# Attention stage of a gated cross-attention kernel: normalisation in three pieces, other steps for transposes and layer norm

## The edit

The normalisation of a group was one call: transpose of the sums, reciprocal, transpose back and the product into `att`, all after the row maximum of one step (11 modulo 16). It becomes three calls at steps 11, 12 and 13 modulo 16, each behind that step's row maximum. The plan changes: x transposes go from steps 37, 39, 40, 41 to 30, 32, 34, 38; context transposes from 43, 44, 45 to 40, 42, 46; a v fill from 11, 13 to 8, 9; the others as shown. The fills' order, and so which two share a bank, follows from it: q3 (24, 25, 27), x0 (30), k3 (28, 29, 31), and c0 (40), c1 (42), q0 (41, 43, 44). Layer norm of the next batch runs at other steps.

```diff
--- before.py
+++ after.py
@@ -110,11 +110,11 @@
     HALVES = ((0, 0), (0, 2), (1, 0), (1, 2))
     assert T == 4 and HG == 4 and CT == 4 and CKT == 3
 
-    PLAN = [((0, 1, 3), "q", 1, 0), ((4, 5, 7), "k", 1, 0), ((11, 13), "v", 1, 0)]
+    PLAN = [((0, 1, 3), "q", 1, 0), ((4, 5, 7), "k", 1, 0), ((8, 9), "v", 1, 0)]
     PLAN += [((16, 17, 19), "q", 2, 0), ((20, 21, 23), "k", 2, 0), ((24, 25, 27), "q", 3, 0), ((28, 29, 31), "k", 3, 0)]
-    PLAN += [((32, 33), "v", 2, 0), ((35, 36), "v", 3, 0)]
-    PLAN += [((s,), "x", c, 1) for c, s in enumerate((37, 39, 40, 41))] + [((s,), "c", c, 1) for c, s in enumerate((43, 44, 45))]
-    PLAN += [((47, 48, 49), "q", 0, 1), ((51, 52, 53), "k", 0, 1), ((60, 61), "v", 0, 1)]
+    PLAN += [((s,), "x", c, 1) for c, s in enumerate((30, 32, 34, 38))]
+    PLAN += [((35, 36), "v", 2, 0), ((37, 39), "v", 3, 0)] + [((s,), "c", c, 1) for c, s in enumerate((40, 42, 46))]
+    PLAN += [((41, 43, 44), "q", 0, 1), ((48, 49, 51), "k", 0, 1), ((60, 61), "v", 0, 1)]
     HEAD = [("x", c) for c in range(CT)] + [("c", c) for c in range(CKT)] + [("q", 0), ("k", 0), ("v", 0)]
     later = [(tuple(b * BT + s for s in steps), kind, n, b + ahead) for b in range(B) for steps, kind, n, ahead in PLAN if b + ahead < B]
     later += [((g * GT + GT + 1,), "m", g, 0) for g in range(GROUPS)]
@@ -144,7 +144,7 @@
     def uses(g, slots):
         return g // slots + 1
 
-    LAST = TILES + TURN + WEIGH + NORM + 2
+    LAST = TILES + TURN + WEIGH + NORM + 4
 
     with ExitStack() as ctx:
         sb, ps, sem = make_pools(nc, ctx)
@@ -295,7 +295,7 @@
                     write_parts(i)
                 for i in read_at.get(s, []):
                     stack(i)
-                u = s - TURN - WEIGH - NORM - 1
+                u = s - TURN - WEIGH - NORM - 3
                 if u >= 0 and u % GT == GT - 1:
                     g = u // GT
                     sp.wait_ge(att_done, g + 1)
@@ -319,7 +319,7 @@
             pool.wait_ge(keep["made"], MADE)
             deviation(0)
             for s in range(LAST):
-                if s % BT == 16 and s // BT + 1 < B:
+                if s % BT == 10 and s // BT + 1 < B:
                     deviation(s // BT + 1)
                 u = s - TURN
                 if 0 <= u < TILES and u % HG == HG - 1:
@@ -546,13 +546,17 @@
                 dve.wait_ge(score_full, s + 1)
                 dve.tensor_reduce(top[g % 2][:, n:n + 1], score_bank[s % 2][:], AX_X, ALU.max).then_inc(top_done, 1)
 
-            def normalise(g):
+            def denominators(g):
                 dve.wait_ge(weighed, (g + 1) * T)
                 dve.transpose(sumT[:], sum_bank[:]).then_inc(norm, 1)
                 dve.wait_ge(norm, 3 * g + 1)
                 dve.reciprocal(rinv[:], sumT[:].rearrange("p (q d) -> p q d", d=D)[:, :, 0]).then_inc(norm, 1)
+
+            def turn_denominators(g):
                 dve.wait_ge(norm, 3 * g + 2)
                 dve.transpose(rinvT[:], rinv[:].unsqueeze(2).to_broadcast([P, S // D, D])).then_inc(norm, 1)
+
+            def normalise(g):
                 dve.wait_ge(norm, 3 * g + 3)
                 if g >= 2:
                     dve.wait_ge(att_out[g % 2], 16 * (g // 2))
@@ -580,7 +584,11 @@
                     row_max(s)
                 u = s - TURN - WEIGH - NORM
                 if 0 <= u < TILES and u % GT == GT - 1:
-                    normalise(u // GT)
+                    denominators(u // GT)
+                if 0 <= u - 1 < TILES and u % GT == 0:
+                    turn_denominators(u // GT - 1)
+                if 0 <= u - 2 < TILES and u % GT == 1:
+                    normalise(u // GT - 1)
                 for i in at_step.get(s if s < 0 else s - 1, []) if s else []:
                     if FILLS[i][1:] == ("q", 0, 0):
                         weights_low(2)
@@ -593,14 +601,14 @@
                         dve.tensor_tensor(nan_acc[:, b * CT:(b + 1) * CT], qsum[:], ksum[:], ALU.mult).then_inc(nan_sum, 1)
                 b, q = s // BT + 1, s % BT
                 if 0 <= s and b < B:
-                    if q in range(9, 9 + T):
-                        layernorm_stats(b, q - 9)
-                    if q == 14:
+                    if q in range(4, 4 + T):
+                        layernorm_stats(b, q - 4)
+                    if q == 9:
                         layernorm_sums(b)
-                    if q == 28:
+                    if q == 21:
                         layernorm_deviation(b)
-                    if q in range(29, 29 + T):
-                        layernorm(b, q - 29)
+                    if q in range(22, 22 + T):
+                        layernorm(b, q - 22)
 
 
 def projection(nc, keep, early, x, attn_dram, rows_dram):
```

## What the kernel has to compute

```python
def _layernorm(x, axis=-1, eps=1e-05):
    m = jnp.mean(x, axis=axis, keepdims=True)
    v = jnp.var(x, axis=axis, keepdims=True)
    return (x - m) / jnp.sqrt(v + eps)
...
q = (query @ Wq + bq).reshape(B, Nq, H, D).transpose(0, 2, 1, 3)
k = (key_value @ Wk + bk).reshape(B, Nkv, H, D).transpose(0, 2, 1, 3)
v = (key_value @ Wv + bv).reshape(B, Nkv, H, D).transpose(0, 2, 1, 3)
attn = jnp.einsum('bhqd,bhkd->bhqk', q, k) * scale
attn = jnp.clip(attn, -CLAMP, CLAMP)
attn = jax.nn.softmax(attn, axis=-1)
...
x = jnp.einsum('bhqk,bhkd->bqhd', attn, v).reshape(B, Nq, Cq)
...
x = x + jnp.tanh(g_xattn[0]) * _L0_xattn_ref(_layernorm(x, axis=-1), ctx_768, ...)
x = x + jnp.tanh(g_ffn[0]) * _L0_ffn_ref(_layernorm(x, axis=-1), ...)
```

## Where the time went without the edit

| what | value |
| --- | --- |
| median of 3 executions | 2049.9 us |
| the profiled execution's own time | 2054.1 us |
| its span | 2052.4 us |
| TensorE (PE) busy over the span | 1836.4 us (89%) |
| VectorE (DVE) busy | 1194.1 us (58%) |
| ScalarE (ACT) busy | 747.1 us (36%) |
| GpSimd (POOL) busy | 476.4 us (23%) |
| PE busy in the 110 us from 370 to 480 us | 105.21 us |
| DVE busy there | 73.78 us |
| ACT busy there | 51.42 us |
| mean granted TensorE clock | 0.954 |

### One profiled run, no edit

The page is one execution under the profiler, slowest core; times in us unless marked ns, Lnnn a source line. Parts: engine busy times, 40 slices in busy tenths (PEclk is TensorE's granted clock), DMA queues, the critical chain, the costliest instruction groups (busy, mean ns, idle before and its releaser), DMA issues. The chain is left out here.

```text
span 2052.4 us, 27135 instructions
## 1 busy us (share of the span) xinstructions
PE 1836.4 (89%) x10318; PEld 1360.4 (66%) x10318; DVE 1194.1 (58%) x2040; ACT 747.1 (36%) x1395; POOL 476.4 (23%) x295
## 2 busy tenths in 40 slices
PE   3899999999999999868983899989999999989897
PEld 3555555555555555236653798888887988877896
DVE  3767676767676766458964645545374545556421
ACT  2344444444444444422210433422242433333320
POOL 1133232323232322333421201212121203030001
PEclk9999999999999999979995899999999999999999
DMA  6444444444445434153314552423142324232200
GB/s 200 129 138 130 133 131 138 132 131 131 126 134 138 131 89 134 32 195 123 123 62 60 199 187 85 137 72 130 64 137 85 114 87 137 87 131 100 84 21 31
DMA packets 142203, 237.45 MB, mean 116 GB/s; under 512 B 33095, under 2 KB 37703, under 8 KB 142032
## 3 DMA queue, kind: packets, MB, share of 16 engines
q1 hardware_dynamic: 132176, 205.97, 33.4%
q0 software_dynamic: 9888, 29.48, 4.2%
HBM read 176.35 MB, written 71.63 MB: 121 GB/s over the span
## 5 line engine op out<-in xcount | busy, mean ns | idle before, releaser
L547 DVE TENSOR_REDUCE top<-score_bank 128x1 f32<-128x512 f32 x512 | 346.5, 687 | 271.9 <-PE score_bank L383 271.6
L483 ACT ACTIVATE prob<-turn_bank 128x512 f32<-128x512 f32 x512 | 299.6, 597 | 377.1 <-PE turn_bank L394 375.6
L314 POOL TENSOR_SCALAR prob<-prob 128x2048 f32<-128x2048 f32 x128 | 242.6, 1895 | 559.0 <-ACT prob L483 559.0
L1338 ACT ACTIVATE gel<-up_bank,b1s 128x384 f32<-128x384 f32 x256 | 149.1, 582 | 488.1 <-PE up_bank L1232 467.1
L383 PE MATMUL score_bank<-ks,qs 96*128 96x512 f32 x512 | 230.2, 451 | 38.2 <-DVE top L547 21.2
L1430 DVE CAST hh<-gel 128x768 fp32r<-128x768 f32 x128 | 71.7, 560 | 307.7 <-ACT gel L1338 306.5
L1232 PE MATMUL up_bank<-gTh,w1l 128*128 128x256 f32 (+1 forms) x1024 | 187.6, 306 | 41.9 <-issue 29.7
L383 PEld LDWEIGHTS score_bank<-ks,qs 96*128 96x128 f32 x512 | 97.6, 191 | 176.6 <-issue 103.5
L394 PE MATMUL turn_bank<-qs,ks 97*128 97x512 f32 x512 | 206.4, 405 | 6.8 <-DMA qs<-shift_dram 4.3
L1232 PEld LDWEIGHTS up_bank<-gTh,w1l 128*128 128x128 f32 x1024 | 158.7, 195 | 47.7 <-issue 32.3
L1232 PE MATMUL up_bank<-gTh,w1h 128*128 128x256 f32 (+1 forms) x1024 | 185.2, 304 | 2.2 <-issue 2.2
(11 more groups left out here) (197 smaller groups left out, 2594.9 us busy)
## 6 DMA issues: line engine op xcount, KB each, us to landing
w1s<-in_L_ffn_w SPq DMA_DIRECT2D x32, 1024.0 KB, 5.0
w2s<-in_L_ffn_w SPq DMA_DIRECT2D x32, 1024.0 KB, 5.2
qs<-parts_q SPq DMA_DIRECT2D x96, 256.0 KB, 4.0
ks<-parts_k SPq DMA_DIRECT2D x96, 256.0 KB, 4.9
xn<-in_x SPq DMA_DIRECT2D x8, 1024.0 KB, 6.4
parts_q<-qh SPq DMA_DIRECT2D x32, 256.0 KB, 2.1
parts_q<-ql SPq DMA_DIRECT2D x32, 256.0 KB, 2.2
parts_k<-kh SPq DMA_DIRECT2D x32, 256.0 KB, 2.7
```

The costliest lines, as they stand in the source:

```text
L314: pool.tensor_scalar(prob[n % QUADS][:], prob[n % QUADS][:], 1.0, EXP_FLOOR, ALU.min, ALU.max).then_inc(clipped, 1)
L483: act.activation(prob[n % QUADS][:, j, :], turn_bank[u % 2][:], ACT.Exp).then_inc(exp_done, 1)
L547: dve.tensor_reduce(top[g % 2][:, n:n + 1], score_bank[s % 2][:], AX_X, ALU.max).then_inc(top_done, 1)
L1338: act.activation(gel[f % 2][:, half * HALF:(half + 1) * HALF], up_bank[n % 2][:, 0:HALF], ACT.Gelu, bias=b1s[:, c * FT + f:c * FT + f + 1] ...
```

## Expected

TensorE was taken to set the attention's pace; new waits of 6.5 + 2.1 + 1.4 = 10.0 us a batch against 4.7, 5.3 us more, made about 40 us over 7 to 8 batches: 2088 us, range 2050 to 2112.

## Measured

Run time went up by 1.9%.

The changed kernel takes 2089.61 us (median of 4, 2084.58 to 2089.75) against 2049.93 us (2043.12 to 2054.79) beside it: ratio 1.019, 95% interval 1.0157 to 1.0223, slower by 39.7 us. The profiled execution has a span of 2088.0 us.

A forecast was written before the change was run, and what follows sets the result against it.

The forecast's parts named there:

- The waits of before: TensorE's attention waits for VectorE, 21.2 us before scores and 16.1 us before context transposes; most of both should go.
- The first part of k3 at step 28: It shares its bank with q3, which ends at step 27: 2.7 us against 0.6 us, so a 2.1 us wait.
- q0 at step 41: It waits for c0 of step 40: 1.9 us against 0.5 us, so 1.4 us a batch.
- The first weighing of a group: At step 14, its banks are freed by a product behind three row maxima, after 5.1 us; TensorE waits 3 us.
- The other three groups: Their first weighings also wait for the product, but fills cover most: 0.5, 2 and 1 us.
- The whole term of 6.5 us a batch: Waits of the first weighings at all four groups of a batch, summed to 6.5 us.
- Layer norm at other steps: Layer norm of the next batch at its new steps was to change next to nothing.

## Looking back

### Why the prediction was right

The main cause of the measured outcome is the new plan, at three places of each batch. With x0 and x1 one step later, q0's parts at steps 43 to 45 and one v fill back at steps 11 and 13, and everything else as changed (normalisation in pieces, new layer norm steps, the other new fills), the kernel took 2040.0 us against 2055.3 us for the kernel before (ratio 0.992), where the change as made has a ratio of 1.019. These three places act in two ways. TensorE's waits went from 4.7 to 7.6 us a batch and fell to 4.4 us with the three places mended; and the time for which TensorE's clock was granted at half went from 2.8 to 5.1 us a batch and fell to nothing. Neither of the other parts explains it: the pieces alone on the old plan had a ratio of 1.0026, the layer norm steps alone 0.997, and undoing only the pieces in the changed kernel left 1.022.

The prediction said 2088 us and 5.3 us more a batch; measured were 2089.6 us and 4.7 us a batch, of which 2.9 us are waits and about 1.2 us, by estimate (half of the 2.3 us more at half clock), slower products. A batch is 64 steps, each with one score product, and a group is 16 of them; its first weighing overwrites the banks from which VectorE makes `att` of the group before. The fills between the scores are transposes (x0 to x3, c0 to c2) and projections (q, k, v with the number of the group or part); each uses one of two banks, which VectorE's low pass must have read first. Point by point:

- The waits of before would mostly go. Right: the context transposes' 16.1 us went wholly, the scores' wait fell from 21.2 to 9.1 us. The 16.1 us were seven waits of 2.3 us, one a batch and only at the third context transpose, not at each one as the prediction says. That they come from four normalisation operations in one step is less than half of it: with the normalisation in pieces on the old plan this wait was still 1.4 us, and only the new plan took it away. In four of six batches the half clock of the kernel before came behind this wait; in the changed kernel it comes behind the waits at steps 14 and 28.
- The first part of k3 at step 28 shares its bank with q3, which ended at step 27, and would wait 2.1 us. Right: step 28 grew by 2.11 us with the same products, the row shows 1.84 us of idle time. With the first two x transposes one step later k3 no longer shares this bank; step 28 was 1.18 us again and the ratio fell from 1.019 to 1.010. But of that gain of 1.9 us a batch only 0.4 us are waits, as 0.80 us came before a weighing and 0.81 us before the second x transpose in place of the 1.84 us; the rest came with less half clock (13.7 us over six batches in place of 30.7 us).
- q0 at step 41 would wait 1.4 us for c0. Right within 0.3 us: the rows show 1.16 us. With only q0's three parts moved from steps 41, 43, 44 to 43, 44, 45 the ratio was 1.0086; a part of that comes from the part at step 45, which covers a wait of the weighing.
- The first weighing of a group would wait 3 us at step 14, where v parts no longer fill steps 11 to 13. Right in sum, wrong in make-up. The waits were 0.73 us before a score and 1.14 us before the weighing, 1.9 us. The weighing then ran with the clock granted mostly at the lower level and took 3.14 us in place of 1.86 us, 1.3 us more, so 3.2 us in all. Of six batches, five had step 14 at 4.84 to 5.22 us, and one at 3.73 us. The one had these waits too, but a full clock. The prediction did not have the clock at all. By the Trainium skill, "TensorE: Matmul & The Clock Gate", Part 1, an idle TensorE is throttled to 1.2 GHz and activity releases it to 2.4 GHz; the trace agrees as far as the granted 0.58 behind a stretch with 1.47 of 3.40 us busy goes.
- The other three groups would add 0.5, 2 and 1 us. Mis-sized, too high: at step 30 the weighing shows no wait for the product, at step 46 it waits 1.15 us, and at step 62 it waits 0.35 us, for ScalarE's v and not for the product, while step 61 lost 0.62 us. The whole term of 6.5 us a batch was about 4.7 us (3.2 + 1.15 + 0.35), and 1.3 us of that are the clock.
- Not foreseen: k0 now begins at step 48, right behind c2 of step 46, and its first products need c2's low part. The context's low pass is waited for fourteen times, seven times by q0 and seven times by k0. With q0 moved, seven were left with 5.4 us in all, so this costs 0.8 us a batch.
- Layer norm at other steps would change next to nothing. Too low: the new layer norm steps alone in the kernel before gave a ratio of 0.997, so without them the change would probably have been slower still. With the pieces they do more: where the pieces ran with the old layer norm steps and the old plan, one weighing a batch waited 3.21 us.

So the waits at step 28 and 41 were foreseen with their causes, and the total came out near partly by luck: the weighings were taken too high, and the clock, k0 and the layer norm were left out. In the profiled executions the attention is 37.5 us longer. All of TensorE's waits in it grew from 62.5 to 81.8 us, 19.3 us more: 45.5 - 28.2 = 17.3 us are the large ones, and 2 us the small ones (for ScalarE's v, for k3's low pass and the like). The granted clock stood at half for 51.2 us of the attention against 27.3 us, and half of the difference, 12 us, is an estimate of what that cost. A part of these 12 us is seen apart from waits, behind the last score: that stretch lasted 30.5 to 30.7 us in the three kernels that had no half clock in it, 32.6 to 32.8 us in three that had about 5 us, the kernel before among them, and 36.1 us in the changed one, with 13.7 us. That is 3.5 us of the slowdown, and it isn't the later `att` product: two of the three shortest have that too, and the kernel before with only the new layer norm steps, which doesn't have it, has 36.4 us with 14.1 us of half clock. The last 6 us or so are not told apart here. What each of the new waits costs alone can't be summed from single runs, because a wait removed at one place lets the next engine catch up.

### What to carry to other kernels

In a pipeline of in-order engines with two alternating buffers, an order of fills fixes which fill waits for which reader: before moving one fill, write down for each fill the step at which its buffer was last filled, and how many operations the reader has ahead of it. A gap of one step cost waits of 1.2 to 1.8 us here, a gap of two steps 0.8 us, and a gap of three steps, at q0, none. Spreading a burst of VectorE work over three steps frees its own queue, but also puts what others wait for behind two more operations; keep long TensorE work (here the v parts) in just those steps. And read the granted clock beside the waits: the step from 7.6 us of waits a batch back to 4.4 us gave back 5.9 us, because the clock no longer fell. A gain in time alone doesn't show that a wait is gone; with two transposes moved, the time fell by what the wait had cost, while four fifths of the wait stood at two other places.

### What the runs showed of the hardware

- TensorE need not be idle outright for the clock to fall. In the changed kernel two waits of 0.73 and 1.14 us with four products between and around them were followed by a granted clock of 0.58 over the next 3.2 us, and a weighing of 3.14 us in place of 1.86 us. It isn't certain either: in one of six batches the same two waits left the clock at full speed. One wait of 1.84 us a batch was followed by half clock in four of six batches; cut into two of 0.8 us in another order, in none. With the waits at these steps cut down (v parts put back in steps 11 and 13, x0, x1 and q0 moved) the half clock fell from 51.2 to 6.8 us of the attention.
- Over eight kernels a batch less its waits grew from 97.1 us with no half clock to 101.6 us with 8.5 us of it, about half a microsecond for each, with a scatter of up to 1 us between.
- A VectorE operation on 4 elements a partition took 1.90 us in place of 0.16 us when it started 0.01 us after GpSimd's 1.89 us clip and ended with it. The Trainium skill, "SBUF — State Buffer", Terms, calls the port pair that both engines use "Lock-allocated, exclusive, held for the full instruction"; this trace agrees, since 398.68 + 1.90 is 0.02 us behind 398.67 + 1.89. In the kernel before, another operation of the layer norm took 1.15 us where 0.15 us is its time in the changed one, so moving small operations to other steps also changes what they meet.
